# An eleven-slot gate/up ring filled along the base stage, and down weights in halves, in an eight-core FFN kernel

### What is the reference?

```
# x (8, 256, 1024) f32; W (1024, 1024) f32; W_gate, W_up (3584, 1024) f16; W_down (1024, 3584) f16
base   = einsum('btd,od->bto', x, W)
logits = einsum('btd,ed->bte', x, Wr) + 5 * one_hot(language_id)
gates  = softmax weights of the top 2 of 8 experts
y      = base + 2 * einsum('bter,bte,eor->bto', einsum('btd,erd->bter', x, A), gates, B)
gate   = einsum('bsh,mh->bsm', y, W_gate)
up     = einsum('bsh,mh->bsm', y, W_up)
out    = x + einsum('bsm,hm->bsh', silu(gate) * up, W_down)
```

### What was edited?

The ring has 11 slots: the three new ones lie at 160 KB, and `sg` moves from 168 to 172 KB. The loads of the first 11 tiles are spread: tiles 0 and 1 right behind W, 2 and 3 when 4 base blocks are done, 4 and 5 at 5 blocks, then one at 6, 7 and 8 blocks, tile 9 at the first split block of y and tile 10 at the last. Down weights travel in halves of 448 KB. Ten halves (blocks 0 to 4) go out after gate/up tiles 1, 3, ... 19. Blocks 5, 6 and 7 are loaded in the down stage, after the first, second and third finished head; the store of block 0 goes out ahead of the load of block 7, the other stores behind it.

```diff
@@ -41,7 +41,9 @@
 A_CUTS = (0, 2, 5, 8)
 SEEN_Y = 6
 HALVED_W = 2
-GU_SLOTS = 8
+GU_SLOTS = 11
+GU_FIRST = 8
+WD_EARLY = 5
 TAIL = 6
 WARM = 16
 KEEP = 10
@@ -82,11 +84,12 @@
 
         x_raw = sb("x_raw", 0, [P, KC, T], F32)
         y = sb("y", 8, [P, KC, 2, T], F16)
-        gu_ring = sb("gu_ring", 16, [P, GU_SLOTS, 2, KC, P], F16)
+        gu_ring = sb("gu_ring", 16, [P, GU_FIRST, 2, KC, P], F16)
+        gu_more = sb("gu_more", 160, [P, GU_SLOTS - GU_FIRST, 2, KC, P], F16)
         wd = sb("wd", 48, [P, OC, MC, P], F16)
         hf = sb("hf", 104, [P, MC, T], F32)
         h = sb("h", 132, [P, MC, 2, T], F16)
-        sg = sb("sg", 168, [P, 2, T], F32)
+        sg = sb("sg", 172, [P, 2, T], F32)
         o_sb = sb("o_sb", 174, [P, 3, T], F32)
 
         w_raw = sb("w_raw", 48, [P, OC, KC, P], F32)
@@ -172,6 +175,11 @@
 
             return (2 + o) % BANKS
 
+        def gu_slot(m):
+
+            i = m % GU_SLOTS
+            return gu_ring[:, i] if i < GU_FIRST else gu_more[:, i - GU_FIRST]
+
         def gu_bank(m):
 
             return (2 + m) % BANKS
@@ -211,26 +219,44 @@
                 sp.dma_start(w_raw[:, o], W[o]).then_inc(d_w[o], 16)
 
             def load_gu(m):
-                if m >= GU_SLOTS:
-
-                    sp.wait_ge(s_gu, m - GU_SLOTS + 1)
-                sp.dma_start(gu_ring[:, m % GU_SLOTS], Wgu[m]).then_inc(d_gu[m % GU_SLOTS], 16)
-
-            def load_wd(o):
-                if o == 0:
-
-                    sp.wait_ge(s_y, OC)
-                    sp.wait_ge(s_mxown, 1)
-                    sp.wait_ge(s_ylo, KC)
-                sp.dma_start(wd[:, o], Wd[o]).then_inc(d_wd[o], 16)
-
-            for m in range(MC):
-                load_gu(m)
-                if m >= GU_SLOTS and m % 2 == 0 and m // 2 - GU_SLOTS // 2 < OC:
-                    load_wd(m // 2 - GU_SLOTS // 2)
-            for o in range(OC):
+                sp.dma_start(gu_slot(m), Wgu[m]).then_inc(d_gu[m % GU_SLOTS], 16)
+
+            def load_wd(o, half):
+                ms = slice(half * MC // 2, (half + 1) * MC // 2)
+                sp.dma_start(wd[:, o, ms], Wd[o, :, ms]).then_inc(d_wd[o], 16)
+
+            def store(o):
                 sp.wait_ge(s_o, o + 1)
                 sp.dma_start(outT[:, o], o_sb[:, o % 3]).then_inc(d_out[o % 3], 16)
+
+            load_gu(0)
+            load_gu(1)
+            for pair in range(1, 3):
+                sp.wait_ge(s_y, 3 + pair)
+                load_gu(2 * pair)
+                load_gu(2 * pair + 1)
+            for m in range(6, 9):
+                sp.wait_ge(s_y, m)
+                load_gu(m)
+            sp.wait_ge(s_mxown, 1)
+            sp.wait_ge(s_ylo, 1)
+            load_gu(9)
+            sp.wait_ge(s_ylo, KC)
+            load_gu(10)
+            for used in range(1, 2 * 2 * WD_EARLY):
+                sp.wait_ge(s_gu, used)
+                if used + GU_SLOTS - 1 < MC:
+                    load_gu(used + GU_SLOTS - 1)
+                if used % 2 == 1:
+                    load_wd(used // 4, used // 2 % 2)
+            for o in range(WD_EARLY, OC):
+                sp.wait_ge(s_head, o - WD_EARLY + 1)
+                if o == OC - 1:
+                    store(0)
+                load_wd(o, 0)
+                load_wd(o, 1)
+            for o in range(1, OC):
+                store(o)
             for i in range(3):
                 sp.wait_ge(d_out[i], 16 * len(range(i, OC, 3)))
 
@@ -307,7 +333,7 @@
                 else:
                     pe.wait_ge(s_hf, m - BANKS + 1)
                 bank = banks[:, gu_bank(m), :]
-                w = gu_ring[:, m % GU_SLOTS]
+                w = gu_slot(m)
 
                 steps = [(s, k) for k in range(KC) for s in range(2)]
                 if m:
@@ -324,7 +350,7 @@
             def down(o, tail):
 
                 if not tail:
-                    pe.wait_ge(d_wd[o], 16)
+                    pe.wait_ge(d_wd[o], 2 * 16)
                 if o < BANKS // 2:
                     pe.wait_ge(s_hf, MC - BANKS + 2 * o + tail + 1)
                 else:
```

### Where does the old version spend its time?

One profiled execution on the slowest core, in us unless ns is written; L12 is line 12 of the kernel. 1 busy time (PEld: TensorE's weight loads), 2 busy tenths in 40 slices (PEclk: granted clock), 3 DMA queues, 4 the chain that ended last, 5 costly groups with the idle time before them and its releaser, 6 DMA issues.

```text
span 197.1 us, 3571 instructions; the slowest of 8 cores (194.4 to 197.1 us)
## 1 busy us (share of the span) xinstructions
PE 187.1 (95%) x1548; PEld 161.9 (82%) x1548; DVE 75.3 (38%) x178; ACT 44.6 (23%) x83; POOL 9.2 (5%) x20
## 2 busy tenths in 40 slices
PE   7979799939999999999999999999999999999994
PEld 2568688826888888888888888888888888888883
DVE  0759999227132131312313122386545211111111
ACT  3556570018010100101011010373503000000000
POOL 0010067000000000000000000000000000000000
PEclk9999999985999999999999999999999999999999
DMA  4999999400197798889889633000000010000000
GB/s 124 231 330 321 300 345 328 160 1 3 43 336 241 257 312 261 277 278 309 246 283 336 240 111 106 0 3 0 0 3 0 5 52 27 28 10 20 30 27 27
DMA packets 9231, 29.62 MB, mean 150 GB/s; under 512 B 1280, under 2 KB 2688, under 8 KB 9216
## 3 DMA queue, kind: packets, MB, share of 16 engines
q1 hardware_dynamic: 9216, 29.40, 45.8%
HBM read 28.34 MB, written 1.05 MB: 149 GB/s over the span
## 4 chain that ended last, share of the span: by engine, by line
PE 81%; DVE 7%; DMA 4%; issue 3%; SPq 2%; ACT 1%; POOL 0%; DVEq 0%; ACTq 0%
PE banks L319 51%; PE banks L338 25%; DMA w_raw<-W 4%; PE banks L282 3%; PE banks L283 1%; DVE w_lo L396 1%; DVE w_lo L402 1%; SPq L189 1%; PE banks L299 1%; SPq L193 1%; PE banks L300 0%; DVE y_part L436 0%; ACT w_hi L634 0%; ACT y L659 0%; DVE y L506 0%
## 5 line engine op out<-in xcount | busy, mean ns | idle before, releaser
L319 PE MATMUL banks<-y,gu_ring 128*128 128x256 f16 x896 | 100.5, 277 | 3.5 <-DVE y L506 3.5
L319 PEld LDWEIGHTS banks<-y,gu_ring 128*128 128x128 f16 x896 | 88.9, 99 | 15.2 <-issue 3.8
L338 PE MATMUL banks<-h,wd 128*128 128x256 f16 x448 | 49.1, 273 | 0.0
L338 PEld LDWEIGHTS banks<-h,wd 128*128 128x128 f16 x448 | 43.8, 98 | 5.1
L512 DVE SCALAR_TENSOR_TENSOR hf<-banks,y_sc,sg 128x256 f32<-128x256 f32 x28 | 13.5, 484 | 62.9 <-ACT sg L665 62.9
L665 ACT ACTIVATE sg<-banks,y_sc 128x256 f32<-128x256 f32 x28 | 13.3, 473 | 74.7 <-PE banks L319 74.7
L282 PE MATMUL banks<-xs,w_hi 128*128 128x512 f32 x64 | 22.8, 396 | 2.3 <-DVE w_lo L396 1.3
L283 PE MATMUL banks<-xs,w_lo 128*128 128x256 f32 x64 | 17.9, 280 | 0.0
L282 PEld LDWEIGHTS banks<-xs,w_hi 128*128 128x128 f32 x64 | 12.0, 187 | 5.3 <-DVE w_lo L396 1.5
L545 DVE SCALAR_TENSOR_TENSOR o_sb<-banks,h_sc,x_raw 128x256 f32<-128x256 f32 x8 | 3.9, 483 | 29.7 <-PE banks L338 29.7
L283 PEld LDWEIGHTS banks<-xs,w_lo 128*128 128x128 f32 x64 | 12.1, 189 | 0.0
(11 more groups left out here) (81 smaller groups left out, 73.9 us busy)
## 6 DMA issues: line engine op xcount, KB each, us to landing
gu_ring<-Wgu SPq DMA_DIRECT2D x28, 512.0 KB, 6.7
wd<-Wd SPq DMA_DIRECT2D x8, 896.0 KB, 9.4
w_raw<-W SPq DMA_DIRECT2D x6, 512.0 KB, 13.9
x_raw<-xT SPq DMA_DIRECT2D x4, 256.0 KB, 5.6
w_raw<-W SPq DMA_DIRECT2D x4, 256.0 KB, 8.2
outT<-o_sb SPq DMA_DIRECT2D x8, 128.0 KB, 1.9
bt_raw<-BT SPq DMA_DIRECT2D x1, 512.0 KB, 11.4
a_raw<-AT SPq DMA_DIRECT2D x2, 192.0 KB, 6.1
```

Of the source, the lines that this page charges most:

```text
L319: mm = MM(bank[:, s * T:(s + 1) * T], w[:, s, k, :], y[:, k, part], start=(at == 0 and part == 1), stop=(k == KC - 1 and part == 0), skip_ ...
L338: mm = MM(bank, wd[:, o, m, :], h[:, m, part], start=(m == ms[0] and part == 1), stop=(m == ms[-1] and part == 0))
```

### How fast was the old version?

| | before |
|---|---|
| median of 3 runs | 198.57 us (198.15 to 200.46) |
| the profiled execution's own time | 199.17 us |
| its span (the slowest core, core 4) | 197.1 us |
| spans of the 8 cores | 194.4 to 197.1 us |
| mean granted TensorE clock of the cores | 0.982 to 1.0 |
| TensorE matmul busy (PE) | 187.1 us, 95% |
| bytes read from HBM by the core | 28.34 MB |

### What happened to the run time?

The edit cost 1.4% of the run time.

The kernel became slower: 201.95 us median of 10 runs against 199.24 us before, ratio 1.0141 (95% interval 1.0095 to 1.0188). The profiled execution took 201.97 us; its slowest core, now core 1, has a span of 200.2 us. The mean span of the eight cores went from 195.74 to 198.96 us. Some executions of any of these kernels have the cores of one die slower at a lower granted clock: among them one of the ten here (228.34 us) and four of the five of the change with an early reduction further down, so that its ratio of 1.0290 is the least certain.

A forecast was written before the change was run, and what follows sets the result against it. TensorE was taken to bound the kernel where the change acts, with only the hand-over able to move the end: 198.57 + 0 + 0 + 0.3 = 198.9 us, range 197.3 to 200.8, within 2% at 0.89.

The forecast's parts named there:

- Weights are never waited for in the gate/up and down stages: Gate/up and down stages from 44.68 us: no matmul waits for a weight tile, so earlier or smaller loads gain 0.
- Less traffic does not quicken the matmuls: Gate/up and down matmuls: 9.30 a microsecond at both 280 and 1 GB/s, so changed traffic has term 0.
- The down weights loaded in the down stage come in time: Down stage: last load issued at about 162 us, needed at about 188 us, takes 8 us; term 0.
- the 162 us reckoned: Down stage: forecast issue time of the last down-weight load, after three head parts.
- The hand-over grows by 0.3 us: GpSimd's 5.04 us "issue" wait before its reduction: tile 7, issued at about 38.1 us, lengthens it by 0.3 us.
- a fifth of its 1.7 us: Hand-over: perhaps a fifth of tile 7's transfer (0.52 MB at 310 GB/s, 1.7 us) is passed on to the wait.
- The sum: Whole kernel: 198.57 + 0 + 0 + 0.3 = 198.9 us.
- few bytes: Hand-over: the 33 GB/s in GpSimd's wait was taken as its code being fetched, which needs few bytes.
- The strongest way to a slower kernel: Hand-over: code fetch queues behind tiles 6, 7, 8 on every core, 5.04 us doubles, 203.6 us; over 2% slower 0.07.
- two grounds: Against the slower case at the hand-over: the fetch needs few bytes, and TensorE is busy until 41.2 us anyway.

The follow-up runs named there:

- the change with an early reduction: The change plus one more GpSimd partition reduction, on a spare tile at the start of GpSimd's program; ratio to before 1.0290 (1.0221 to 1.0360), on another chip.

### Why was the prediction wrong?

The change's main effect is at the hand-over from the base stage to the gate/up stage. GpSimd has to load the code of its maximum reduction there, and this takes longer while weight tiles travel. The change issues tiles 2 to 8 one or two at a time as base blocks finish (the pacing), and this put 2.3 MB of traffic where 1.0 MB had been. The stretch from GpSimd's last elementwise piece to the reduction grew from 7.07 to 9.68 us in the mean of the cores, the first gate/up matmul moved from 44.77 to 47.26 us, and the kernel went from 199.24 to 201.95 us. With tiles 4 to 8 issued only after the reduction the stretch took 5.98 us and the kernel 197.28. That the stretch is a code load is read from its place and its length; that traffic lengthens it is measured.

- **Weights are never waited for in the gate/up and down stages, so that their loads can gain nothing there.** Right. On the slowest cores the two stages took 100.60 and 48.92 us against 100.54 and 48.92.
- **Less traffic does not quicken the matmuls.** Right: 9.25 matmuls a microsecond at 226 GB/s, 9.26 at 1 GB/s.
- **The down weights loaded in the down stage come in time.** Right; the last went out at about 166 us, later than the 162 us reckoned, and TensorE has no idle time before a down matmul. With the tiles before the reduction issued as in the kernel before, and the 11 slots, halves and down-stage loads kept, the kernel took 197.79 us, ratio 0.9974 (0.9936 to 1.0013).
- **The hand-over grows by 0.3 us, as tile 7 alone falls into GpSimd's wait and a fifth of its 1.7 us is passed on.** This step failed. The place was right; the tiles and the size were not. In the mean of the cores it was 2.5 us in the first gate/up matmul and 0.7 us behind it. The 0.7 us were given no term: after the longer idle time of TensorE the granted clock stood at half at the start of the gate/up stage on seven cores and not on three, and a core that fell took 151.4 to 152.5 us from its first gate/up matmul to the end, one that did not 149.8 to 150.5.

The sum also began at 198.57 us, the median of three runs, where ten gave 199.24. The kernel grew by 2.7 us where 0.3 was forecast.

The 0.3 us rested on two readings that the runs contradict. First, the load was taken to start with the wait in the chain, at 36.91 us, so that only tile 7 seemed to meet it. It starts at 33.7 us, when GpSimd has finished its elementwise work and changes its configuration; a chain shows only the part of a load that is waited for. Tile 7 did go out when forecast (38.38 us on the slowest core), but tiles 4 and 5, issued from 32.02 us, and tile 6, issued at 35.20, meet the load too, and they are what counts most. With tiles 7 and 8 held back until after the reduction the kernel still took 201.58 us; with tiles 4 to 8 held back it took 197.28 us. Secondly, the 33 GB/s in a window of the wait were taken to be the code, hence "few bytes". With the tiles held back the windows show 0 GB/s and the code is loaded all the same, so that the 33 GB/s were most likely the tail of the ring's loads, and the rows say nothing of how many bytes the code has. The share of "a fifth" that was passed on was a guess with no row behind it.

The load also had less slack than its 5.04 us on the path suggested. Without any traffic it takes about 6 us, so that the kernel before was already paying some: 7.07 us in the mean. For the price without traffic the Trainium skill, "GPSIMD Engine Reference", section "Instruction dispatch", says that the first call of a freshly loaded kernel pays about 6 us (5.95 us measured) that no instruction of the profile shows. The trace agrees: 5.75 to 6.02 us on seven of eight cores without traffic, under "issue". With traffic the measurement goes beyond that figure, to 8.1 to 11.7 us in the change.

The strongest way to a slower kernel was named, a load queued behind tiles 6, 7 and 8 that doubles the wait, at 203.6 us. Its direction came true about half as strongly, and mostly by tiles 4 to 6. It was held unlikely on two grounds, few bytes and a TensorE that is busy until 41.2 us; the first was the same 33 GB/s, and the second does not help where the reduction starts only at 44.5 us in the mean.

What stays open is where load and tiles meet: the core's own DMA queues, the memory that it shares with others, or something else. In the kernel before, the four cores that began the load last (35.66 to 37.08 us) took 5.88 to 6.37 us for it and the other four (33.15 to 33.74 us) 7.58 to 8.46, with 0.87 to 1.01 and 0.82 to 1.13 MB of their own traffic, as if the neighbours' traffic counted as well; no run separates the two.

### What carries over to other kernels?

When a change moves transfers in time, ask of each stretch that was quiet what it was quiet for. A wait under "issue" before a GpSimd instruction may be a code load that began at GpSimd's last other instruction, long before the chain shows it; measure it from there, over all cores, and keep large transfers out of all of it. Tiles that are not yet needed can be held back: with tiles 4 to 8 issued only after the reduction this kernel took 197.28 us, the lowest median of all. Spread through the load they left it 2.7 us slower than before. And when TensorE will idle longer, look in the rows for what its granted clock does afterwards, core by core: here about a fifth of the loss went with it.

### What did the runs show of the hardware?

- GpSimd's load of the partition reduction took 5.75 to 6.02 us on seven of eight cores with no DMA traffic (6.78 us on the eighth), and 8.1 to 11.7 us with 2.1 to 2.6 MB travelling in the meantime.
- GpSimd did not keep both codes, to judge by its waits. In a kernel before that ran one spare reduction at the start of GpSimd's program, the next tensor-tensor subtraction waited 9.7 to 13.2 us, and the second reduction waited again, 5.6 to 6.0 us. This early call made the kernel 4% slower.
- The code does not show in the DMA rows: windows inside the load read 0 GB/s.
- With TensorE's gap at the hand-over at 1.9 us in the mean (none on one core) three of eight cores began the gate/up stage with a stretch at the half clock, with 4.6 us seven did; the fall cost a core about 1 to 2 us.
